# Order of two GpSimd jobs at the head of a step in a chunked TTT layer with a routed FFN

## What was changed

In GpSimd's program, at the head of each step, the two residual additions of the step before are now issued ahead of the splits of the two weight quarters, instead of behind them. In steps without a split the order is the same.

```diff
     for t in range(NT):
         more = t + 1 < NT
-        for m in split_pair(t):
-            presplit(m)
         if t > 0:
             residual_x1(t - 1, 0)
             residual_x1(t - 1, 1)
+        for m in split_pair(t):
+            presplit(m)
         scattered = scatters(t)
         next(scattered, None)
         xb(t)
```

## What the kernel has to compute

```python
def step(carry, kvq):
    W, b = carry
    k, v, q = kvq
    g = 2.0 / d_h * (W @ k + b - v)
    W = W - LR * jnp.outer(g, k)
    b = b - LR * g
    return ((W, b), W @ q + b)

x = layernorm(x + ttt(x, theta_K, theta_V, theta_Q, W0, b0))
shared = silu(x @ sW1 + sb1) @ sW2 + sb2
activation = sqrt(softplus(x @ routing_W.T + expert_bias))     # top 2 of 8 are kept
hdn = silu(einsum('nd,edh->enh', Xf, rW1) + rb1[:, None, :])
routed = einsum('ne,end->nd', cf, einsum('enh,ehd->end', hdn, rW2) + rb2[:, None, :])
x = layernorm(x + shared + routed)
```

## Where the time went without the edit

| | us |
|---|---|
| median of 3 runs | 2286.43 (2284.52 to 2286.68) |
| the profiled execution's own time | 2286.43 |
| its span in the profile | 2284.6 |
| TensorE busy | 2193.5 (96%) |
| VectorE busy | 1532.6 (67%) |
| ScalarE busy | 891.8 (39%) |
| GpSimd busy | 1225.5 (54%) |

### One profiled run, no edit

One profiled execution on the slowest core, in us unless ns is written; L12 is line 12 of the kernel. 1 busy time (PEld: TensorE's weight loads), 2 busy tenths in 40 slices (PEclk: granted clock), 3 DMA queues, 4 the chain that ended last, 5 costly groups with the idle time before them and its releaser, 6 DMA issues.

```text
span 2284.6 us, 40089 instructions
## 1 busy us (share of the span) xinstructions
PE 2193.5 (96%) x12834; PEld 1899.2 (83%) x12834; DVE 1532.6 (67%) x3666; ACT 891.8 (39%) x1943; POOL 1225.5 (54%) x1168
## 2 busy tenths in 40 slices
PE   7999999999999999999999999999889999999896
PEld 6888888888888888888888887888679988998775
DVE  5666666665666777565666667765546555998798
ACT  4333333333333333333333333333255555555444
POOL 1345444444454433655555553255557777777677
PEclk9999999999999999999999999999889999999998
DMA  5211212122112111122111111000754436997896
GB/s 172 74 65 65 75 65 84 70 88 75 65 65 74 38 47 38 47 88 79 65 38 42 42 45 49 29 29 20 281 193 138 145 109 209 306 303 243 312 313 216
DMA packets 112201, 257.18 MB, mean 113 GB/s; under 512 B 21618, under 2 KB 23282, under 8 KB 109056
## 3 DMA queue, kind: packets, MB, share of 16 engines
q1 hardware_dynamic: 83776, 187.35, 23.5%
q0 software_dynamic: 27936, 67.22, 8.8%
q10 hardware_dynamic: 288, 0.04, 0.0%
HBM read 160.36 MB, written 105.26 MB: 116 GB/s over the span
## 4 chain that ended last, share of the span: by engine, by line
PE 80%; DVE 10%; issue 3%; DMA 2%; POOL 2%; ACT 1%; DVEq 0%; SPq 0%; POOLq 0%; ACTq 0%
PE banks L115 23%; PE banks L116 23%; PE banks L117 23%; PE banks L121 4%; PE banks L762 2%; DVE xc L1118 2%; PE banks L503 1%; PE banks L789 1%; DVE b_Y L1118 1%; PE banks L541 1%; DMA W<-wd 1%; PE banks L595 1%; DVE b_small L1661 1%; DMA RG<-ys 1%; DVE W L1115 1%
## 5 line engine op out<-in xcount | busy, mean ns | idle before, releaser
L115 PE MATMUL banks<-W 128*128 128x512 f32 (+1 forms) x2040 | 752.2, 369 | 11.1 <-DVE W L1115 8.0
L117 PE MATMUL banks<-W 128*128 128x512 f32 (+1 forms) x2040 | 717.9, 352 | 0.0
L116 PE MATMUL banks<-W 128*128 128x512 f32 (+1 forms) x2040 | 716.7, 351 | 0.0
L115 PEld LDWEIGHTS banks<-W 128*128 128x128 f32 x2040 | 387.7, 190 | 60.1 <-DVE W L1115 8.2
L117 PEld LDWEIGHTS banks<-W 128*128 128x128 f32 x2040 | 386.7, 190 | 54.8
L116 PEld LDWEIGHTS banks<-W 128*128 128x128 f32 x2040 | 388.2, 190 | 46.9
L1718 POOL TENSOR_TENSOR W<-S,W 128x512 fp32r<-128x512 f32 (+1 forms) x249 | 326.2, 1336 | 135.2 <-ACT W L833 134.5
L833 ACT ACTIVATE W<-banks 128x512 fp32r<-128x512 f32 x320 | 191.0, 597 | 488.1 <-DVE banks L1115 217.3
L1718 POOL TENSOR_TENSOR X<-X,B 128x1024 f32<-128x1024 f32 x32 | 76.8, 2399 | 404.4 <-DMA X<-in_x 404.3
L833 ACT ACTIVATE W<-S 128x512 fp32r<-128x512 f32 (+1 forms) x256 | 161.7, 653 | 220.6 <-DVE S L1115 213.3
L1115 DVE TENSOR_TENSOR W<-banks,W 128x512 fp32r<-128x512 f32 x192 | 132.5, 690 | 139.0 <-ACT W L833 139.0
(11 more groups left out here) (164 smaller groups left out, 4397.3 us busy)
## 6 DMA issues: line engine op xcount, KB each, us to landing
RG<-ys SPq DMA_DIRECT2D x128, 256.0 KB, 4.2
XT<-in_xT SPq DMA_DIRECT2D x32, 512.0 KB, 3.5
X<-in_x SPq DMA_DIRECT2D x32, 512.0 KB, 3.5
x1d<-X SPq DMA_DIRECT2D x64, 256.0 KB, 2.2
wd<-RG SPq DMA_DIRECT2D x32, 512.0 KB, 3.9
W<-wd SPq DMA_DIRECT2D x16, 1024.0 KB, 16.8
out<-b_Y SPq DMA_DIRECT2D x64, 256.0 KB, 4.4
zd<-X SPq DMA_DIRECT2D x52, 256.0 KB, 2.0
```

What stands on the lines that cost most here:

```text
L115: e.matmul(o, ll, rh, start=start, stop=False, skip_group_check=True)
L116: e.matmul(o, lh, rl, start=False, stop=False, skip_group_check=True)
L117: return e.matmul(o, lh, rh, start=False, stop=stop, skip_group_check=True)
```

## Timing with the edit

New time over old: 1.008, so slower.

| | us |
|---|---|
| before, in the same measurement | 2285.47 median (2283.52 to 2286.68) |
| changed kernel | 2302.74 median (2300.41 to 2308.31) |
| ratio | 1.008, 95% interval 1.0059 to 1.0100 |
| span of the changed kernel's profiled execution | 2294.2 |
| that execution's own time | 2296.03 |

The change costs 17 us, some 0.8%. The forecast was no change.

A forecast was written before the change was run, and what follows sets the result against it. The prediction took TensorE to bound the kernel around the change, busy 1539.83 of 1570.00 us. With 0 us removed and 0 us added, 16 times over, it forecast 2286.4 us, range 2283.6 to 2289.2.

The forecast's parts named there:

- What bounds the stage: Over 80 to 1650 us, TensorE bounds the kernel, busy 1539.83 of 1570.00 us; the change adds and removes no work.
- Where the additions go: In GpSimd's 4.62 us idle before the quarters land, the additions run from 544.6 to about 547.2 us; splits stay put.
- 0 us added, 16 times over: In the 16 split steps, nothing downstream gets its data sooner or later: 0 us removed, 0 us added each.
- The strongest way to end slower: Late transposes make additions delay splits past 3.6 us slack, then stores and X's load; 1 us per step, 2302 us; chance 0.05.

## Looking back

### Why the prediction was wrong

**What bounds the stage: right.** TensorE is busy nearly all of the first stage, and its own work is the same after the change (2193.5 us in both). Just for that reason a delay of 1.2 us in something that it needs next lengthens the step by about 1.2 us (51.86 us and not 50.71).

**Where the additions go: right.** They were expected to fill GpSimd's idle time ahead of the quarters' landing, from its end of the split of XT on. They do: 552.34 to 554.87 us in one step, 2.20 us before the quarters were there. The splits start 4.70 us behind the split of XT, before 4.62. The store of z comes 13.2 us behind it and not 12.1, late with the whole step: the VectorE addition ahead of it still waits 1.63 us for TensorE, as before.

**"0 us added, 16 times over": the step that failed.** The prediction put the cost of running the two additions in GpSimd's idle time at nothing. It followed only who waits for the moved operations by a semaphore, and did not ask what VectorE does at the time that they move to. VectorE does a product of two SBUF operands there (`xc`, a small matrix of the state update, times a constant table, 128x256), 0.42 us when alone. While GpSimd does those additions, which read SBUF, that product is held until they are over: it takes 1.59 us when it starts 1.23 us behind the first of the two, which take 2.53 us as a pair. This is the main cause. It hit 15 of the 16 split steps (eleven by 1.18 us, four by 0.89) and spared step 1, which had been hit before: 15.4 us in sum. The first stage's last product came 16.3 us later, of a measured loss of 17 us.

What shows it: when only the overlap was taken away, with the additions still ahead of the splits, the kernel took 2286.73 us, that of before (2287.29 us, ratio 0.9994). When the old order was kept and two additions of the same length (2.54 us) were put into the idle time, it took 2303.15 us (ratio to before 1.0065, the change 1.0080, with overlapping intervals). With shorter additions there (2.04 us) the product took 1.08 us and the kernel 2295.22 us. With four memsets over the same moment it took 2288.19 us and the product 0.42 us. So it is neither the order nor a busy GpSimd, but reading by both. The Trainium skill, page "SBUF — State Buffer", section "Who interferes with whom", states that rule, for a VectorE instruction with two SBUF inputs against a GpSimd instruction that reads SBUF, and these runs agree with it. Held only to the end of the addition that ran when it was issued, the product would have lost some 0.05 us in the step above (an estimate from its rows); it lost 1.17 us because the second addition went ahead of it too.

**How it reaches TensorE.** What TensorE waits for is not the product but X1l (the low part of the transposed x1), which stands behind it in VectorE's queue: its waits for X1l rose from 13.4 to 28.6 us in the first stage. With X1l put ahead of the product in the changed kernel, they were 4.0 us and the kernel took 2277.40 us, though the product still took 1.11 us. Part of that gain has nothing to do with the hold: 5.9 of the 13.4 us of before lay, for the most part, in steps where the product was not held and X1l merely stood late in the queue.

**The strongest way to end slower: right size by luck, wrong reason.** The prediction named 2302 us, by 1 us lost in each of 16 steps, and gave slower a chance of 0.05. But it put the loss on late transposes of X, by which the additions would hold back the splits. The splits started when their quarters landed, 2.20 us behind the additions in the step above; the 1 us was an assumption and no row stood behind it.

**What the trace of before could have told.** The loss was in it, in steps without a split (1, 14, 16 and 22 to 26), where nothing keeps the residual additions from starting at once. Step 14 of the kernel before:

```profile
747.30 2.55 POOL L1718 TENSOR_TENSOR X<-X,brows 128x512 f32<-128x512 f32 x2
```

```profile
748.53 1.60 DVE L1115 TENSOR_TENSOR MM<-xc,smallc 128x256 f32<-128x256 f32 x1
```

And the durations of that product over the whole kernel before, min/median/max in ns, beside those of the changed kernel:

```profile
L1115 DVE TENSOR_TENSOR MM<-xc,smallc x32: 424/425/1915, 40.5 to 1622.7; 128x256 f32<-128x256 f32 x32
```

```profile
L1115 DVE TENSOR_TENSOR MM<-xc,smallc x32: 424/1310/2074, 40.1 to 1639.0; 128x256 f32<-128x256 f32 x32
```

One form of one instruction with a minimum of 424 and a maximum of 1915 ns is work that is sometimes held (the maximum stands in the last step, beside other GpSimd work than the residual additions). In the split steps the splits, which waited for the quarters, had kept the additions out of its way. The change made the steps with a split like those without.

A second instruction showed the same, in both kernels: another product of VectorE with two SBUF inputs (`gd` times a table) runs while GpSimd subtracts one SBUF tile from another (`W<-S,W`). Kernel before, 80 to 900 us:

```profile
L1115 DVE TENSOR_TENSOR MM<-gd,smallc 128x128 f32<-128x128 f32 x16 | 22.1, 1380 | 0.0
```

It took 1380 ns at the mean there, and 284 to 286 ns in steps 18 to 26, where no such subtraction ran beside it.

### What to carry to other kernels

When work moves on GpSimd, look at what VectorE does at the new time, not only at who waits for what: here a VectorE operation with two SBUF inputs was held by GpSimd additions that read SBUF, to the end of a pair of them. Look for it in the spread of durations of one form of instruction (minimum against maximum, or mean of before against after), since a held instruction counts as busy and stands in no list of waits. Idle time on an engine is free to fill only if what fills it does not hold another engine; where it does, a wait that shifts it by 1.7 us takes the loss away (2286.73 us), and so does moving the result that TensorE needs next ahead of the exposed operation (2277.40 us, with a gain of its own).

### What the runs showed of the hardware

- Two additions back to back on GpSimd held VectorE's product through both: it started 1.23 us behind the first (1.28 us long) and ended only after the second. In another step, where it started 1.22 us behind, it got in between, took 0.42 us, and the pair took 2.81 us and not 2.53. A difference of 0.01 us or less decides over 1.2 us.
- Not every GpSimd operation that is under way holds the product. In step 17 of the kernel before it took 0.42 us in the course of a pair of small power operations (128x16) that took 5.77 us, and which read SBUF as well. So the length of GpSimd's operation is not enough to tell; how much it reads may be what counts, which no run here tested.

```profile
908.30 5.77 POOL L1718 TENSOR_TENSOR WT<-WT,mhalf 128x16 f32<-128x16 f32 x2
909.93 0.42 DVE L1115 TENSOR_TENSOR MM<-xc,smallc 128x256 f32<-128x256 f32 x1
```

- Two GpSimd additions of 128x512 took 2.04 us with the same tile as both operands and 2.54 us with two different ones, and that half microsecond a pair moved the time from 1.0034 to 1.0065 of that of before.
- VectorE's operations with one operand in PSUM were not held: X1l (128x512, out of a bank and one SBUF tile) took 0.68 us while the residual additions ran beside it (546.90 us in the run with X1l moved), and never more than 0.69 us in any run. The chain of `xc` kept 0.22 us an operation while GpSimd split XT beside it.
